# Embedding gathers with a bounds check into prefilled buffers, in place of a table scan

**Profiler page.** One profiled execution on the slowest core, in us unless ns is written; L12 is line 12 of the kernel. 1 busy time (PEld: TensorE's weight loads), 2 busy tenths in 40 slices (PEclk: granted clock), 3 DMA queues, 4 the chain that ended last, 5 costly groups with the idle time before them and its releaser, 6 DMA issues.

```text
span 548.5 us, 10904 instructions
## 1 busy us (share of the span) xinstructions
PE 385.4 (70%) x3146; PEld 316.5 (58%) x3146; DVE 288.2 (53%) x803; ACT 76.7 (14%) x192; POOL 406.1 (74%) x434
## 2 busy tenths in 40 slices
PE   0342331898699799797979979699796979952443
PEld 0231320696667668586767857578585866842232
DVE  6558887786286457463673635646365563600000
ACT  2245554000010001000010100101001000100000
POOL 5777777777777777777777777777777777777773
PEclk9999999999799999797997979989797897975555
DMA  7445554333333333233323333333233333333331
GB/s 170 72 73 121 119 120 73 29 27 27 28 28 28 27 26 28 26 26 26 26 26 26 27 26 27 26 26 26 25 27 28 25 28 27 28 26 26 28 26 16
DMA packets 20141, 22.25 MB, mean 41 GB/s; under 512 B 8310, under 2 KB 10743, under 8 KB 20123
## 3 DMA queue, kind: packets, MB, share of 16 engines
q0 software_dynamic: 13760, 14.12, 31.0%
q1 hardware_dynamic: 5322, 7.40, 4.6%
q10 hardware_dynamic: 1042, 0.48, 0.4%
HBM read 21.96 MB, written 0.01 MB: 40 GB/s over the span
## 4 chain that ended last, share of the span: by engine, by line
POOL 72%; issue 25%; DMA 1%; PE 1%; POOLq 1%; ACT 0%; DVE 0%; ACTq 0%; DVEq 0%
POOL x L216 72%; DMA x<-L_rec_sparse_tables_dram,rows 1%; DMA field_ids<-n_r_sparse_features_dram 1%; PE h_ps L431 1%; PE xt_ps L417 0%; POOLq L96 0%; POOLq L225 0%; ACT xt L357 0%; PE h_ps L435 0%; POOLq L213 0%; POOLq L214 0%; ACTq L330 0%; ACT y L402 0%; DVE weighed L245 0%; ACT xt L356 0%
## 5 line engine op out<-in xcount | busy, mean ns | idle before, releaser
L216 POOL DMA_INDIRECT x<-L_rec_sparse_tables_dram,rows x398 | 375.6, 944 | 121.3 <-issue 121.3
L276 DVE TENSOR_SCALAR mask<-reach_of_ps,numbers 125x384 bf16<-125x384 bf16 x600 | 203.2, 410 | 157.9 <-PE picked_ps L446 156.5
L446 PE MATMUL picked_ps<-mask,high_mid 125*128 125x256 bf16 (+1 forms) x1200 | 214.2, 261 | 4.6 <-issue 1.0
L446 PE MATMUL picked_ps<-mask,low 125*128 125x256 bf16 (+1 forms) x1200 | 209.6, 258 | 0.0
L417 PE MATMUL xt_ps<-eye,x 128*128 128x128 f32 x212 | 46.6, 344 | 114.4 <-DMA x<-L_rec_sparse_tables_dram,rows 114.3
L446 PEld LDWEIGHTS picked_ps<-mask,high_mid 125*128 125x128 bf16 (+1 forms) x1200 | 104.9, 103 | 32.3 <-issue 17.9
L446 PEld LDWEIGHTS picked_ps<-mask,low 125*128 125x128 bf16 (+1 forms) x1200 | 102.5, 103 | 11.6
L417 PEld LDWEIGHTS xt_ps<-eye,x 128*128 128x128 f32 x212 | 30.1, 172 | 125.0 <-DMA x<-L_rec_sparse_tables_dram,rows 123.2
L431 PE MATMUL h_ps<-w,xt 128*128 128x128 f32 x424 | 76.0, 326 | 31.4 <-ACT xt L357 30.3
L357 ACT COPY xt<-xt_ps 128x512 f32<-128x512 f32 (+1 forms) x68 | 33.3, 490 | 393.9 <-PE xt_ps L417 393.0
L431 PEld LDWEIGHTS h_ps<-w,xt 128*128 128x128 f32 x424 | 63.7, 226 | 39.5 <-ACT xt L357 36.5
(11 more groups left out here) (41 smaller groups left out, 70.0 us busy)
## 6 DMA issues: line engine op xcount, KB each, us to landing
x<-L_rec_sparse_tables_dram,rows POOLq DMA_INDIRECT x398, 3.3
loaded_rows<-L_rec_sparse_tables_dram SPq DMA_DIRECT2D x20, 280.0 KB
w<-in_L_rec_W_dram SPq DMA_DIRECT2D x1, 896.0 KB
loaded_rows<-L_rec_sparse_tables_dram SPq DMA_DIRECT2D x20, 32.5 KB
x<-in_L_rec_user_emb_dram,rows POOLq DMA_INDIRECT x16
x<-in_L_rec_item_emb_dram,rows POOLq DMA_INDIRECT x16
field_ids<-n_r_sparse_features_dram ACTq DMA_DIRECT2D x1, 208.0 KB, 3.0
w_scan<-in_L_rec_W_dram ACTq DMA_DIRECT2D x4, 32.0 KB
```

Of the source, the lines that this page charges most:

```text
L216: nc.gpsimd.indirect_dma_start(out=x[s][:, f * emb:(f + 1) * emb], out_offset=None, in_=table, in_offset=bass.IndirectOffsetOnAxis(ap=rows ...
L276: nc.vector.tensor_scalar(mask[k][:], reach_ps, numbers[:holders, bass.ds(j * MASKS + k, 1)], None, ALU.is_equal).then_inc(mask_ready, 1)
L446: mm = nc.tensor.matmul(picked_ps[:, at:at + size], part[:, bass.ds(j * MASKS + (a * REACH + k), 1), :].rearrange("p r e -> p (r e)"), mas ...
```

**Timings so far.**

- time, median of 2 runs: 551.0 us
- span of the profiled execution: 548.5 us
- GpSimd (POOL): 406.1 us busy, 74%, 434 instructions
- TensorE (PE): 385.4 us busy, 70%, 3146
- VectorE (DVE): 288.2 us busy, 53%, 803
- ScalarE (ACT): 76.7 us busy, 14%, 192
- chain that ended last: POOL 72%, issue 25%, DMA 1%, PE 1%
- gather queue (software_dynamic): 13760 packets, 14.12 MB

**Computes.**

```python
# B = 2048, 26 sparse fields, EMB = 64, HIDDEN = 128; user and item tables have
# 125000 rows, each of the 26 sparse tables 12500; float32
ue = user_emb[user_ids]
ie = item_emb[item_ids]
se = jax.vmap(lambda t, idx: t[idx], in_axes=(0, 1), out_axes=1)(sparse_tables, sparse_features)
concat = jnp.concatenate([ue, ie, se.reshape(B, -1)], axis=-1)     # 2048 x 1792
h = jax.nn.relu(concat @ W1 + b1)                                  # 1792 x 128
return jax.nn.sigmoid(h @ W2 + b2)
```

**Change tried.** The scan goes: its loads, splits, masks, matmuls and all its buffers. All 28 columns of all 16 tiles are gathered, 448 gathers in unrolled code. Each tile has an x buffer of its own, so gathers never wait for a buffer to come free. The last row of each table is loaded, broadcast over the partitions; ScalarE copies these rows into a tile's whole x buffer before it is gathered into, from the second tile on. Those tiles' indices are clamped to the table's size rather than to its last row, and their gathers carry a bounds check that skips such ids. TensorE's order becomes a pipeline: the next group is transposed before the current one is multiplied.

```diff
+GROUPS = [(0, 4), (4, 8), (8, 12), (12, 13), (13, 14)]
+PLAIN = 1
+AHEAD = 2
...
-        x = [sb(f"x{s}", [P, features]) for s in range(SLOTS)]
+        x = [sb(f"x{t}", [P, features]) for t in range(tiles)]
+        last_rows = sb("last_rows", [P, columns, emb])
...
         @block.gpsimd
         def _(pool):
+            for t in range(tiles):
+                for g, (first, last) in enumerate(GROUPS):
+                    for f in range(first * per_chunk, last * per_chunk):
+                        if t == 0 and f in (0, 2):
+
+                            pool.wait_ge(rows_ready, 1 + f // 2)
+                        if t == PLAIN and f == 0:
+                            pool.wait_ge(rows_ready, 4)
+                        if t >= PLAIN and f == 0:
+                            pool.wait_ge(prefilled, t - PLAIN + 1)
                         table = (user_emb, item_emb)[f] if f < 2 else sparse_rows
+                        size = vocab if f < 2 else sparse_vocab
+                        skip = dict(bounds_check=size - 1, oob_is_err=False) if t >= PLAIN else {}
                         nc.gpsimd.indirect_dma_start(
-                            out=x[s][:, f * emb:(f + 1) * emb], out_offset=None, in_=table,
-                            in_offset=bass.IndirectOffsetOnAxis(ap=rows[s][:, f:f + 1], axis=0),
+                            out=x[t][:, f * emb:(f + 1) * emb], out_offset=None, in_=table,
+                            in_offset=bass.IndirectOffsetOnAxis(ap=rows[:, t, f:f + 1], axis=0),
-                            element_offset=max(f - 2, 0) * sparse_vocab * emb,
-                        ).then_inc(gathered[s][g], DMA_INC)
+                            element_offset=max(f - 2, 0) * sparse_vocab * emb, **skip,
+                        ).then_inc(gathered[t][g], DMA_INC)
...
+            table_rows(field_ids[:, :PLAIN, :], wrap[:, :PLAIN, 2:], rows[:, :PLAIN, 2:], sparse_vocab, sparse_vocab - 1, 2)
+            table_rows(pairs[:, PLAIN:, :], wrap[:, PLAIN:, 0:2], rows[:, PLAIN:, 0:2], vocab, vocab, 4)
+            table_rows(field_ids[:, PLAIN:, :], wrap[:, PLAIN:, 2:], rows[:, PLAIN:, 2:], sparse_vocab, sparse_vocab, 6)
...
+            for f, table in enumerate((user_emb, item_emb)):
+                act.dma_start(last_rows[:, f, :], table[vocab - 1:vocab, :].broadcast_to([P, emb])).then_inc(last_rows_loaded, DMA_INC)
+            act.dma_start(last_rows[:, 2:, :], sparse_tables[:, sparse_vocab - 1:sparse_vocab, :].rearrange("f a e -> a f e")
+                          .broadcast_to([P, fields, emb])).then_inc(last_rows_loaded, DMA_INC)
...
+            def prefill(t):
+                nc.scalar.copy(x[t][:], last_rows[:].rearrange("p f e -> p (f e)")).then_inc(prefilled, 1)
+
+            act.wait_ge(last_rows_loaded, 3 * DMA_INC)
+            for t in range(PLAIN, PLAIN + AHEAD):
+                prefill(t)
+            for t in range(tiles):
+                for g, (first, last) in enumerate(GROUPS):
...
+                    nc.scalar.copy(xt[n % 2][:, :size], xt_ps[n % 2][:, :size]).then_inc(moved, 1)
+                if t + PLAIN + AHEAD < tiles:
+                    prefill(t + PLAIN + AHEAD)
...
+            steps = [(t, g) for t in range(tiles) for g in range(groups)]
+            turn(*steps[0])
+            for now, then in zip(steps, steps[1:]):
+                turn(*then)
+                multiply(*now)
+            multiply(*steps[-1])
```

More of the change, by code:

```diff
@@ L24 @@
 F32 = mybir.dt.float32
-BF16 = mybir.dt.bfloat16
 I32 = mybir.dt.int32
@@ L29 @@
 P = 128
+DMA_INC = 16
+GROUPS = [(0, 4), (4, 8), (8, 12), (12, 13), (13, 14)]
+PLAIN = 1
+AHEAD = 2
 SLOTS = 2
[L31 to L34, removed]
 FIRST_SCANNED = 2
 SCANNED = 2
-BLOCKS = [(0, 0), (0, 1), (1, 0)]
+BLOCKS = [(0, 0)]
 REACH = 100
[L39 to L43, removed]
 def rec_mlp(nc, user_ids, item_ids, sparse_ids, user_emb, item_emb, sparse_tables, W1, b1, W2, b2,
@@ L53, in rec_mlp @@
     tiles = B // P
-    steps = tiles // SLOTS
     chunks = features // P
     per_chunk = P // emb
[L57 to L72, removed]
-    sparse_rows = sparse_tables.rearrange("f v e -> (f v) e")
[L75 to L94, removed]
+    columns = fields + 2
+    widest = max(b - a for a, b in GROUPS)
+    groups = len(GROUPS)
+    assert item_emb.shape == user_emb.shape and features == columns * emb
+    assert tiles * P == B and hidden == P and GROUPS[-1][1] == chunks
+    sparse_rows = sparse_tables.rearrange("f v e -> (f v) e")
     with ExitStack() as ctx:
@@ L107, in rec_mlp @@
         field_ids = sb("field_ids", [P, tiles, fields], I32)
[L108 to L113, removed]
+        wrap = sb("wrap", [P, tiles, columns])
+        rows = sb("rows", [P, tiles, columns], U32)
+        last_rows = sb("last_rows", [P, columns, emb])
         warm = sb("warm", [1, 1])
         w1 = sb("w1", [P, chunks, hidden])
-        w1_scan = sb("w1_scan", [P, SCANNED, hidden])
         b1_row = sb("b1_row", [1, hidden])
@@ L121, in rec_mlp @@
         eye = sb("eye", [P, P])
-        numbers = sb("numbers", [P, REACH + 1])
-        x = [sb(f"x{s}", [P, features]) for s in range(SLOTS)]
+        x = [sb(f"x{t}", [P, features]) for t in range(tiles)]
         xt = [sb(f"xt{k}", [P, widest * P]) for k in range(2)]
@@ L127, in rec_mlp @@
         y = sb("y", [P, tiles])
[L128 to L136, removed]
-        xt_ps = [psum(f"xt_ps{k}", [P, widest * P]) for k in range(2)]
[L139 to L145, removed]
+        xt_ps = [psum(f"xt_ps{k}", [P, widest * P]) for k in range(2)]
+        h_ps = [psum(f"h_ps{k}", [P, 512]) for k in range(2)]
         pair_loaded = sem("pair_loaded")
         fields_loaded = sem("fields_loaded")
-        scan_ids_loaded = sem("scan_ids_loaded")
-        scan_ids_ready = sem("scan_ids_ready")
         index_step = sem("index_step")
         rows_ready = sem("rows_ready")
-        later_rows_ready = sem("later_rows_ready")
         weights_loaded = sem("weights_loaded")
-        scan_loaded = sem("scan_loaded")
         head_loaded = sem("head_loaded")
+        last_rows_loaded = sem("last_rows_loaded")
+        prefilled = sem("prefilled")
         ones_ready = sem("ones_ready")
-        zeros_ready = sem("zeros_ready")
-        gathered = [[sem(f"gathered_{s}_{g}") for g in range(len(FULL))] for s in range(SLOTS)]
+        gathered = [[sem(f"gathered_{t}_{g}") for g in range(groups)] for t in range(tiles)]
         turned = sem("turned")
@@ L164, in rec_mlp @@
         raw_ready = sem("raw_ready")
[L165 to L175, removed]
         y_ready = sem("y_ready")
@@ L186, in _ @@
             sp.dma_start(w1[:], W1.rearrange("(c p) n -> p c n", p=P)).then_inc(weights_loaded, DMA_INC)
[L188 to L196, removed]
             sp.wait_ge(y_ready, 1)
@@ L229, in _ @@
         @block.vector
         def _(dve):
[L232 to L235, removed]
-                dve.wait_ge(counter, n + 2)
-                nc.vector.tensor_scalar(to, w, 0.0, float(size - 1), ALU.max, ALU.min).then_inc(done, 1)
-            def head(i, s):
-                dve.wait_ge(multiplied, group_base(i) + ((s + 1) * len(groups_of(i)) + AHEAD))
-                dve.wait_ge(raw_ready, i * SLOTS + (s + AHEAD))
-                nc.vector.scalar_tensor_tensor(
-                    out=weighed[:], in0=h_ps[s][:, :hidden], scalar=0.0, in1=w2_all[:], op0=ALU.max,
-                    op1=ALU.mult, accum_out=raw[:, bass.ds(i * SLOTS + s, 1)]).then_inc(raw_ready, 1)
@@ L249, in reach @@
-            def reach(u):
-                n = u * 5
-                dve.wait_ge(ids_spread, u + 1)
-                ids = spread_ps[:holders, :width]
-                nc.vector.tensor_scalar(wanted[:], ids, 0.0, float(sparse_vocab), ALU.is_lt, ALU.mult).then_inc(reach_step, 1)
-                dve.wait_ge(reach_step, n + 1)
-                nc.vector.tensor_tensor(wanted[:], ids, wanted[:], ALU.add).then_inc(reach_step, 1)
-                dve.wait_ge(reach_step, n + 2)
-                nc.vector.tensor_scalar(wanted[:], wanted[:], 0.0, float(sparse_vocab - 1), ALU.max, ALU.min).then_inc(reach_step, 1)
-                dve.wait_ge(reach_step, n + 3)
-                nc.vector.tensor_scalar(reach_of[:], wanted[:], numbers[:holders, REACH:REACH + 1], None,
-                                        ALU.subtract).then_inc(reach_step, 1)
-                dve.wait_ge(reach_step, n + 4)
-                nc.vector.tensor_copy(reach_words, reach_of[:].bitcast(U32)).then_inc(reach_step, 1)
@@ L267, in masks @@
-            def masks(u):
-                n = u * 5
-                with dve.Fori(0, rounds) as j:
-                    for k in range(MASKS):
-                        if k == 0:
-                            dve.wait_ge(reach_step, n + 5)
-                        if k % AT_ONCE == 0:
-                            dve.wait_ge(mask_used, u * REACH + (j * MASKS + (k + AT_ONCE)))
```

(235 more changed lines are left out.)

**Predicted.** The prediction took GpSimd's gather chain to bound the kernel: 4 + 35 + 420 X + 9 us of tail + 2.5 us = 50 + 420 X, with X = 1.08 giving 500 us, in a range of 420 to 580.

**After the run.** Slower: a run takes 8.2% more time than it did.

The changed kernel takes 596.2 us (median of 2 runs, 596.12 to 596.26) against 551.0 us: a ratio of 1.082, 95% interval 1.079 to 1.085. The profiled execution's span is 594.2 us against 548.5.

A forecast was written before the change was run, and what follows sets the result against it.

The forecast's parts named there:

- GpSimd's chain of gathers bounds the kernel: GpSimd's queue: 430 gathers, one starting every 1.248 us, make 537 of 548.5 us; TensorE, VectorE and ScalarE follow it.
- the scan that leaves is off that path: Scan, its masks and table loads: not on the gather path, so removing them takes nothing off it.
- 448 gathers in place of 430 cost 22 us: GpSimd's queue: gathers the scan had saved come back, 18 x 1.248 = 22 us more.
- The prefills and last-row loads hide beside tile 0: ScalarE prefills and last-row loads run beside tile 0's 35 us of plain gathers.
- The time is 50 + 420 X: Whole kernel: 4 + 35 + 420 X + 9 us of tail + 2.5 us time over span; X = 1.08 gives 500 us.
- skipped rows shorten it, by some 170 ns in the mean: Gather body on GpSimd: if largely writing 128 row descriptors, skipped rows take about 170 ns off the mean, an estimate.
- The strongest way to the other side: Gather body: fixed work, or every id still read, so skipping saves nothing; about 575 us; slower by over 2%: chance 0.39.
- the 55 ns by which a bounded gather had to become cheaper: Bounded gather on GpSimd: break-even at X = 1.19, a saving of only 55 ns of the 944 ns body.

**Why the prediction was wrong.**

The forecast was faster, 500 us in a range of 420 to 580; measured were 596.2 us, slower by 8.2%. The main cause: the time is the number of gathers times their price on GpSimd, and both rose. Eighteen more gathers cost 22.5 us, and the bounds check lengthens each of 420 bodies from 944 to 997 ns, 22 us together, while skipping rows gives GpSimd nothing back: its median body was 997 ns with none, about 72% and all of the rows skipped. With the check alone taken off, the changed kernel took 574.0 us; with the check alone put on the kernel before, that took 573.5.

- *GpSimd's chain of gathers bounds the kernel, and the scan that leaves is off that path.* Right. The chain after is 75% GpSimd and 21% issue; VectorE's 280 us of busy time and TensorE's 218 went away without a gain.
- *448 gathers in place of 430 cost 22 us.* Right: without the check the changed kernel is 23.4 us slower than the kernel before, of which about 1 us is the net of its earlier start, shorter tail and later close.
- *The prefills and last-row loads hide beside tile 0.* Right: the first checked gather, at 38.80 us, has the same 0.30 us of idle before it as any other.
- *The time is 50 + 420 X, X being the price of a bounded gather.* The form held, but its closeness is in part luck: with the measured X = 1.301 it gives 596.4 us. From the start of the last gather to the end of the span the kernel took 10.4 us and not 8.6; the form makes up for that by counting 420 steps where 419 lie between the first and the last checked gather, and 2.5 us of time over the span where 2.0 came. At the forecast's X = 1.08 it gives 503.6 us, which was rounded to 500.
- *If a gather's body on GpSimd is largely the writing of 128 row descriptors (the orders to the DMA engines), skipped rows shorten it, by some 170 ns in the mean.* This is the step that failed, and the forecast of 500 us rests on it. It was taken without a row behind it. The body did not shorten at all: it grew by 53 ns, whether none, some or all of the rows were skipped. With 64 ids in place of 128 a plain body fell only from 944 to 903 ns; drawn through these two points (an estimate), some 860 of the 944 ns don't depend on the ids. So only some 80 ns were there to save, less than half of the 170, and skipped ids saved none of them: they cost what fetched ids cost. What fills the 860 ns isn't shown.
- *The strongest way to the other side: skipping saves nothing, 575 us.* The direction and the mechanism were right, but it priced the check at nothing. The check costs 53 ns a gather, about the 55 ns by which a bounded gather had to become cheaper for the change to break even; this 22 us is what carried the time past the top of the range.

The saving did arrive, but at the DMA engines: the gather queue moved 4.97 MB in place of 14.12 and took 5.9% of 16 engines, not 31.0%. GpSimd never waited for them. That the gather's span on GpSimd doesn't follow the bytes fits the reading which the Trainium skill gives in "Perfetto Trace Analysis", section "DMA Instruction — SWDGE (GPSIMD)": the instruction's span ends when the descriptors have been generated, not when the data has moved. The runs agree: the span stayed at 997 ns while the bytes fell from 4.57 to 0.11 MB in stretches of about 180 us. Earlier landing gained nothing either. The median gather landed 2.4 us after its issue in place of 3.3; but with the check taken off, when that median was 3.3 us again, the tail from the last gather to the store was the same 4.4 us. The tail is 2.3 us shorter than in the kernel before because of something else in the new kernel; its new order of TensorE's work is the likely part, but wasn't tried alone.

One term stays open. From the store's issue to the end of the span 4.2 us were added, because GpSimd's closing drain ended 9.2 us after its last gather and not 6.6. It stayed at 9.2 without the check, and at 6.6 in the kernel before with it, so it comes with the rebuilt kernel; whether with the unrolled gathers, the 80 gather semaphores or something else wasn't tried. It isn't fixed in the new kernel either: with 64 ids in place of 128 the drain ended 10.2 us after the last body.

**What to carry to other kernels.**

When a queue of gathers bounds a kernel, count the gathers and price one: here a way to fetch fewer rows with as many gathers relieved the DMA engines only. Before building on a cheaper form of an operation, measure that form alone on the kernel at hand; here one added argument on the old kernel showed 53 ns a gather, against a break-even of minus 55. A scan on idle engines that removes gathers outright, 18 here, was worth 22.5 us by their count and step.

**What the runs showed of the hardware that was not expected.**

- A gather's packets don't follow its rows: 14336 packets for 448 gathers, 32 each, in the changed kernel, without the check (14.71 MB) and with 64 ids (2.51 MB) alike; with all rows skipped there were still 4451 packets for some 140 gathers. The Trainium skill says in "DMA: Bandwidth & Descriptors", section "Why a DMA increments its semaphore by 16 and not by 1", that all 16 engines post their increment for a DMA from GpSimd, whatever its shape. A fixed count of packets agrees with that; the runs don't show which packet is which.
- Half the ids shorten a gather's body on GpSimd by little: 903 ns for 64 ids, 944 for 128.
- With the scan gone TensorE's granted clock was close to the lower of its two levels (1.2 and 2.4 GHz): 0.54 of full speed from 100 to 500 us, where TensorE was busy 29% of the time, against 0.90 in the same stretch before, when it was busy 85%. It cost nothing that the spans show: TensorE waited 420 us for gathers, and behind the last gather its clock was no lower than before (0.67 from 584 to 594 us, 0.50 from 540 to 548 before).
